# Layer 0 of a graph network: 44 gathered steps and 54 counted blocks instead of 48 and 50, with counted blocks spread in turns of their own

## The diff under test

A pass of the loop now holds ten turns, each with one counted block, and eight of them with a gathered step as well (`BODY`); five passes run. One turn stands ahead of the loop and three behind it, all with both. That gives 44 gathered steps and 54 counted blocks. Ten turns are thus of a counted block alone, with one transform in them, and no step is gathered beside them. The order of transforms and the waits are now indexed by a turn's own counters (`s` gathered, `m` counted, `n` both). The last gathered block and the last counted block are finished behind the last turn, one after the other. GpSimd's loop over the gathered steps is the same, with 44 instead of 48 steps; its look-up before layer 0 covers 54 counted blocks instead of 50.

```diff
+Turn = namedtuple("Turn", "s m n u v y s_half n_half h_half loads gathers then")
...
+    BODY = (1, 0, 1, 1, 1, 1, 0, 1, 1, 1)
+    BG, BH = sum(BODY), len(BODY)
+    BODIES = (NBK - 5) // (BG + BH)
+    LEAVE = NBK - 3 - BODIES * (BG + BH)
+    LAST = LEAVE // 2 - (1 - LEAVE // 2 % 2)
+    Q = 1 + BODIES * BG + LAST
     NH = NBK - 1 - Q
+    ALONE = NH - 1 - BODIES * BH - LAST
...
-        TURNS = Q + 1
-
-        def var_root(n):
-
-            return 4 * n + 2 if not isinstance(n, int) or n <= TURNS else 4 * TURNS + 2 + 2 * (n - TURNS)
-
-        def counted_root(n):
-
-            return var_root(n) + 3 if not isinstance(n, int) or n < TURNS else var_root(n) + 1
+        def turns_from(i, s, m, kinds, then):
+
+            out = []
+            for k, gathers in enumerate(kinds):
+                n = s + m
+                out.append(Turn(s=i * BG + s, m=i * BH + m, n=i * (BG + BH) + n, u=s % 2, v=m % 2, y=n % 2,
+                                s_half=i * (BG // 2) + s // 2, n_half=i * ((BG + BH) // 2) + n // 2,
+                                h_half=i * ((BG + BH) // 2) + (n - 1) // 2, loads=i * (BH // 2) + (m + 1) // 2 + 1,
+                                gathers=gathers, then=kinds[k + 1] if k + 1 < len(kinds) else then))
+                s, m = s + gathers, m + 1
+            return out
+
+        def body_turns(i):
+            return turns_from(i, 1, 1, BODY, BODY[0])
+
+        FIRST = turns_from(0, 0, 0, (1,), BODY[0] if BODIES else 1)[0]
+        LEAVING = turns_from(0, 1 + BODIES * BG, 1 + BODIES * BH, (1,) + (0,) * ALONE + (1,) * (LAST - 1), 0)
+
+        def spread_root_at(n):
+
+            return 2 * n + 2
...
-                def act_both(s, par, half, gathers, first=False):
-                    read_sums(0, s, 1 - par)
-                    if gathers:
-                        for j in range(J):
-                            stage(0, s + 1, 1 - par, j)
-                    if first:
+                def act_turn(now):
+                    root = spread_root_at(now.n)
+                    if now.gathers:
+                        read_sums(0, now.s, 1 - now.u)
+                        if not isinstance(now.s, int) or now.s + 1 < Q:
+                            for j in range(J):
+                                stage(0, now.s + 1, 1 - now.u, j)
+                    if now is FIRST:
                         cast_rows()
                     for f in range(FILLS):
-                        read_back(s, f)
-                        if f == 1 and not first:
-                            spread_root(var_root(s))
-                        if f == 3:
-                            deg_root(var_root(s) + 1)
-                        if f == 5 and not first:
-                            copy_hT(0, s * 2 - 1, 1)
-                        if f == 7:
-                            spread_root(var_root(s) + 2)
-                        if f == 13:
-                            copy_hT(0, s * 2, 0)
-                    deg_root(counted_root(s))
-                    if not first:
-                        emit_y(0, s * 2 - 1, 1, s - 1, copied=True)
-                    emit_y(0, s * 2, 0, s, copied=True)
-
-                act_both(0, 0, 0, True, True)
-                with act.Fori(0, Q // 2 - 1) as i:
-                    for u in range(2):
-                        act_both(i * 2 + 1 + u, 1 - u, i + u, True)
-                act_both(Q - 1, 1, Q // 2 - 1, True)
-                act_both(Q, 0, Q // 2, False)
-                for m in range(Q + 1, NH + 1):
-                    n = Q + m
-                    for f in range(FILLS if m < NH else 0):
-                        read_back(m, f)
-                        if f == 1:
-                            spread_root(var_root(m))
-                        if f == 5:
-                            copy_hT(0, n, n % 2)
-                    if m < NH:
-                        deg_root(counted_root(m))
-                    else:
-                        spread_root(var_root(m))
-                        copy_hT(0, n, n % 2)
-                    emit_y(0, n, n % 2, n // 2, copied=True)
+                        read_back(now.m, f)
+                        if f == 1 and now is not FIRST:
+                            spread_root(root)
+                        if f == 3 and now.gathers:
+                            deg_root(root + 1)
+                        if f == 5 and now is not FIRST:
+                            copy_hT(0, now.n - 1, 1 - now.y)
+                        if f == 7 and now.gathers:
+                            spread_root(root + 2)
+                        if f == 13 and now.gathers:
+                            copy_hT(0, now.n, now.y)
+                    deg_root(root + (3 if now.gathers else 1))
+                    if now is not FIRST:
+                        emit_y(0, now.n - 1, 1 - now.y, now.h_half, copied=True)
+                    if now.gathers:
+                        emit_y(0, now.n, now.y, now.n_half, copied=True)
+
+                act_turn(FIRST)
+                if BODIES:
+                    with act.Fori(0, BODIES) as i:
+                        for now in body_turns(i):
+                            act_turn(now)
+                for now in LEAVING:
+                    act_turn(now)
+                n, root = Q + NH, spread_root_at(Q + NH)
+                read_sums(0, Q, 1)
+                spread_root(root)
+                deg_root(root + 1)
+                copy_hT(0, n - 1, (n - 1) % 2)
+                spread_root(root + 2)
+                emit_y(0, n - 1, (n - 1) % 2, (n - 1) // 2, copied=True)
+                copy_hT(0, n, n % 2)
+                emit_y(0, n, n % 2, n // 2, copied=True)
...
-                def both(s, u, half, gathers, first=False):
+                def pe_turn(now):
+                    s, m, n, gathers = now.s, now.m, now.n, now.gathers
+                    more, first = not isinstance(m, int) or m + 1 < NH, now is FIRST
                     if first:
                         for j in range(J - 1):
-                            add_tiles(s, u, j, half, 0, K)
+                            add_tiles(s, now.u, j, now.s_half, 0, K)
                         pe.wait_ge(part_ready, 4 * PARTS)
-                    more = gathers or Q + 1 < NH
-                    if not first:
-                        pe.wait_ge(y_read[0], s * (2 * YC) - YC + 1)
-                    count_chunk(s, 0)
-                    pe.wait_ge(applied_read, s + 1)
-                    turn_block(0, s, u)
+                    else:
+                        pe.wait_ge(y_read[0], n * YC - YC + 1)
+                    count_chunk(m, 0)
+                    pe.wait_ge(applied_read, m + 1)
+                    if gathers:
+                        turn_block(0, s, now.u)
                     for k in range(1, CHUNKS):
-                        count_chunk(s, k)
+                        count_chunk(m, k)
                         if k == 3 and not first:
-                            pe.wait_ge(hT_ready[0], s * 2 - 1)
-                            turn_h(0, s * 2 - 1)
-                        if k == 6:
+                            pe.wait_ge(hT_ready[0], n - 1)
+                            turn_h(0, n - 1)
+                        if k == 6 and gathers:
                             if not first:
-                                pe.wait_ge(hT_ready[0], s * 2)
-                            turn_h(0, s * 2)
+                                pe.wait_ge(hT_ready[0], n)
+                            turn_h(0, n)
                         if gathers and k <= 6 and not first:
-                            add_tiles(s, u, (k - 1) // 3, half, *THIRDS[(k - 1) % 3])
-                    pe.wait_ge(block_read[0], s + 2)
+                            add_tiles(s, now.u, (k - 1) // 3, now.s_half, *THIRDS[(k - 1) % 3])
+                    if gathers:
+                        pe.wait_ge(block_read[0], s + 2)
                     if more:
-                        turn_slots(s + 1)
-                    apply_with_y(s, ([] if first else [(s * 2 - 1, 1)]) + [(s * 2, 0)], more,
-                                 (s, u, J - 1, half, 0, K) if gathers else None)
+                        turn_slots(m + 1)
+                    ys = ([] if first else [(n - 1, 1 - now.y)]) + ([(n, now.y)] if gathers else [])
+                    apply_with_y(m, ys, more, (s, now.u, J - 1, now.s_half, 0, K) if gathers else None)
 
                 turn_slots(0)
                 pe.wait_ge(tr_read, 4 * TG)
-                both(0, 0, 0, True, True)
-                with pe.Fori(0, Q // 2 - 1) as i:
-                    for u in range(2):
-                        both(i * 2 + 1 + u, 1 - u, i + u, True)
-                both(Q - 1, 1, Q // 2 - 1, True)
-                both(Q, 0, Q // 2, False)
-                for m in range(Q + 1, NH):
-                    n = Q + m
-                    pe.wait_ge(y_read[0], n * YC + 1)
-                    for k in range(CHUNKS):
-                        count_chunk(m, k)
```

(166 more changed lines are left out.)

## The program it belongs to

```python
h = jnp.maximum(_layernorm(x, axis=-1), 0.0)
x = x + _L0_gnn_ref(h, src, dst, 12500)      # layer 0
h = jnp.maximum(_layernorm(x, axis=-1), 0.0)
x = x + _L1_gnn_ref(h, edge_index, edge_type_65, ...)   # layers 1 and 2

# _L0_gnn_ref
h_src = src_emb * jnp.clip(out_deg, 1.0)[:, None] ** (-0.5)
agg = jax.ops.segment_sum(h_src[edge_src], edge_dst, num_segments=n_dst)
return agg * jnp.clip(in_deg, 1.0)[:, None] ** (-0.5)
# _rgcn_conv, for l in range(2)
mean = segment_sum(x[src], dst * 65 + edge_type) / maximum(cnt, 1.0)
out = einsum('nrd,rdk->nk', mean, W_r) + x @ W_root + b
```

## The kernel as it stood

| | us |
|---|---|
| median of 3 runs (13403.02 to 13415.17) | 13409.78 |
| the profiled execution's own time | 13414.33 |
| its span | 13412.5 |
| layer 0's first h_table gather starts | 623.9 |
| layer 0's last h_table gather starts | 3679.9 |
| layer 1's first y_table gather starts | 3817.1 |

### Its profile

How to read it: one execution, slowest core, us unless ns; L and a number is a source line. 1 busy time by engine, 2 the same in 40 slices (tenths; PEclk the granted TensorE clock), 3 DMA queues, 4 the chain that set the end, 5 groups by cost and what they waited for, 6 DMA issues and landing times.

```text
span 13412.5 us, 139478 instructions
## 1 busy us (share of the span) xinstructions
PE 5105.2 (38%) x38342; PEld 3597.3 (27%) x38637; DVE 5307.4 (40%) x19837; ACT 2353.1 (18%) x5994; POOL 8092.9 (60%) x8399
## 2 busy tenths in 40 slices
PE   3556666666643333333333333422222222222222
PEld 3444444444422212222222122211111111111111
DVE  6733333333345655555555556611111111111112
ACT  4733333433321111111111111100000000000000
POOL 7355555555546666666666666566666666666666
PEclk5666776677766565656656655655555555555555
DMA  2122222222223333333333333311111111111111
GB/s 73 36 79 87 84 90 86 87 84 90 90 106 122 119 116 117 122 120 118 122 115 122 115 115 123 128 30 24 24 24 24 24 24 24 24 24 24 24 24 32
DMA packets 487913, 1012.60 MB, mean 75 GB/s; under 512 B 193284, under 2 KB 238356, under 8 KB 487284
## 3 DMA queue, kind: packets, MB, share of 16 engines
q1 hardware_dynamic: 226100, 741.76, 14.7%
q0 software_dynamic: 261760, 270.20, 8.8%
HBM read 561.79 MB, written 452.87 MB: 76 GB/s over the span
## 4 chain that ended last, share of the span: by engine, by line
another core or an unknown queue 44%; DVE 30%; issue 11%; PE 10%; ACT 3%; DVEq 1%; SPq 0%; ACTq 0%; DMA 0%; POOL 0%; POOLq 0%
DVE w_raw L1471 9%; DVE onehot L1463 5%; DVE w_parts L1463 5%; PE y_ps L1104 5%; DVE same_more L1471 4%; PE block_ps L1189 3%; ACT scr L901 2%; DVE ystage L1426 2%; PE sums_ps L1156 1%; PE y_ps L1181 1%; ACT ystage L892 1%; DVE step_val L1476 0%; PE signs_ps L1181 0%; DVE w_room L1477 0%
## 5 line engine op out<-in xcount | busy, mean ns | idle before, releaser
L764 POOL DMA_INDIRECT rows<-y_table,idx_st x3234 | 3053.1, 944 | 1924.5 <-issue 1157.9
L764 POOL DMA_INDIRECT w_parts<-y_table,idx_st x3212 | 3034.3, 945 | 1693.5 <-issue 936.0
L764 POOL DMA_INDIRECT rows<-h_table,idx_st x1584 | 1700.8, 1074 | 1375.9 <-PE sums_ps L1156 722.6
L1532 DVE TENSOR_SCALAR rr<-rr 128x64 f32<-128x64 f32 x198 | 40.5, 205 | 4673.5 <-remote 4607.5
L1104 PE MATMUL y_ps<-scr,hT 128*128 128x512 bf16 (+1 forms) x2574 | 810.8, 472 | 2110.4 <-ACT hT L878 1147.9
L868 ACT ACTIVATE idx_st<-edges 128x11 int32 (+1 forms) x735 | 143.7, 211 | 8265.7 <-remote 7864.8
L1294 PE MATMUL sums_ps<-onehot,rows 128*64 128x64 f32 x6468 | 809.9, 288 | 1630.3 <-issue 1499.4
L1294 PE MATMUL sums_ps<-w_parts 128*64 128x64 f32 x6424 | 801.4, 285 | 1552.4 <-issue 1420.9
L892 ACT ACTIVATE ystage<-y_ps 128x512 f32<-128x512 f32 (+1 forms) x1782 | 987.1, 567 | 1720.0 <-PE y_ps L1104 783.5
L1294 PEld LDWEIGHTS sums_ps<-onehot,rows 128*64 128x64 f32 x6468 | 687.6, 197 | 1774.2 <-issue 1649.7
L1294 PEld LDWEIGHTS sums_ps<-w_parts 128*64 128x64 f32 x6424 | 676.8, 195 | 1699.9 <-issue 1542.0
(11 more groups left out here) (219 smaller groups left out, 7126.3 us busy)
## 6 DMA issues: line engine op xcount, KB each, us to landing
y_table<-ystage SPq DMA_DIRECT2D x396, 768.0 KB
edges<-key_row SPq DMA_DIRECT2D x198, 832.0 KB
y_table<-ystage SPq DMA_DIRECT2D x198, 608.0 KB
w_raw<-key_row SPq DMA_DIRECT2D x99, 832.0 KB
rows<-y_table,idx_st POOLq DMA_INDIRECT x3234
w_parts<-y_table,idx_st POOLq DMA_INDIRECT x3212
rows<-h_table,idx_st POOLq DMA_INDIRECT x1584
rr<-y_table SPq DMA_DIRECT2D x198, 64.0 KB, 1.8
```

The costliest lines, as they stand in the source:

```text
L764: pool.indirect_dma_start(out=rows_of(l, u)[:, j, k, 0:D], out_offset=None, in_=table, in_offset=bass.IndirectOffsetOnAxis(ap=idx_of(l, u, ...
```

## On the chip

The edit hardly moved the run time (+0.38%).

The changed kernel took 13450.19 us (median of 8 runs, 13439.66 to 13468.02), the kernel before 13400.98 us (median of 8, 13379.89 to 13415.17) beside it: a ratio of 1.0038, 95% interval 1.0027 to 1.0049. It is slower by about 49 us. The profiled execution of the changed kernel took 13449.65 us, with a span of 13447.8 us.

A forecast was written before the change was run, and what follows sets the result against it. It took layer 0's turns, lengthened by gathers beside them, as the bound: -9 us for turns, +10 end transforms, +5 histogram, -5 jumps, net about zero. Forecast 13410 us, 8 in 10 between 13370 and 13450.

The forecast's parts named there:

- Gathers fall inside their own turn, so a turn of its own behind one is quiet.: Layer 0 loop: a full turn exceeds a quiet one by 26 us because of gathers beside it; alone turns escape this.
- the sum: Layer 0, first to last mark (VectorE taking a counted block): 2675 + 37.5 + 315 = 3028 us, against 3037 before.
- 42 full turns at 63.7 us, 2675 us.: Layer 0 loop: 42 turns with gathers beside them keep the old kernel's 63.7 us each, 2675 us together.
- The forecast -9 us for all turns: Layer 0, first to last counted block taken by VectorE: 3028 us after the change against 3037 before.
- Look-up on GpSimd, "it then idles 186.3 us", 5 us.: Before layer 0: GpSimd searches four more blocks, then idles 186.3 us; only disturbing the histogram costs, an estimated 5 us.
- Two blocks to transform behind the last turn, 10 us.: End of layer 0's loop: two blocks instead of one are left to transform, about 10 us more.
- Fewer jumps back, 5 us less.: Layer 0 loop: the longer loop body has fewer jumps back, perhaps 5 us less.
- The other side: full turns shrink by 1.5 us each, 13347 us, or alone turns are disturbed, 13490 us.: Layer 0: gathers spread over quiet turns, saving 63 us (faster by over 0.2%: 0.26); or quiet turns take 40 us (slower: 0.20).

## Review

### Why the prediction was wrong

The main cause of the loss of 49 us: each of the ten full turns (a gathered step and a counted block together, with gathers beside them) ahead of an alone turn (a counted block alone) takes 6 to 7 us longer than the others (69.8 against 63.3 us), because the one-hots for the next gathered step, which VectorE had made in it, went to the alone turn. On another chip, where the kernel before takes 13391.93 us, the changed kernel took 13451.57 us, and with these one-hots put back and all else as changed 13396.51; the ten turns fell from 70.0 to 65.2 us there, the other full ones from 63.7 to 63.0.

- *Gathers fall inside their own turn, so a turn of its own behind one is quiet.* Right. The alone turns have no gather beside them and took 29.8 us each; 31 to 32 had been put in, so this was 17 us better than the sum.
- *42 full turns at 63.7 us, 2675 us.* This step failed. It took the length of a turn as a fixed quantity and asked only whether gathers run in it, not what else leaves a turn whose successor needs no gathered step. Measured 2724.2 us: ten at 69.8 and 32 at 63.3. The forecast -9 us for all turns came out at +23.7; against 63.7 us each the ten account for +61, the other full turns for -13, and the alone ones, against the sum, for -17. With the one-hots put back, on the other chip, all turns came out at -19.5 us.
- *Look-up on GpSimd, "it then idles 186.3 us", 5 us.* The mechanism was right (it does not end last but disturbs the histogram), the size was not: with four more blocks GpSimd's look-up ended about 31 us later (446.5 against 415.9 us) and the histogram of all edges 13.1 us later (615.2 against 602.1), on another chip 13.7 us. The 5 us had no row behind them; what the look-up disturbs is nearly half of its own added time. On a third chip, in the new code with the old 50 counted blocks, the first counted block was taken 12.4 us earlier than with 54.
- *Two blocks to transform behind the last turn, 10 us.* Right: 11.4 us; on another chip 11.3. In the changed kernel's first trace ScalarE waits 8.28 us there for a saved block of `y_table` before it can copy out the next.
- *Fewer jumps back, 5 us less.* Not seen. The new loop code with ten full turns and the old split took 0.9997 [0.9987, 1.0007] of the time before, although its end is about 10 us longer too (35.3 us from the last counted block taken to layer 1's first gather, against 24.9 and 25.0 in the kernel before on two other chips), so some microseconds may have come back in the turns; what from was not isolated. Behind the three jumps back the first turn of a pass took 62.7, 62.7 and 61.7 us there, against a mean of 61.2 in the loop.
- *The other side: full turns shrink by 1.5 us each, 13347 us, or alone turns are disturbed, 13490 us.* Neither happened: the other full turns shrank by 0.4 us, and the alone ones stayed quiet. (Ten alone turns of 40 us instead of 31.5 are 85 us more, which gives 13495 us.) The loss came from a third place that none of the rivals named.

Code loading was the strongest rival once the profile was known, since the loop of two turns had run without a code packet (none in turns 3 to 46) and the loop of ten loads two to four packets of 16 KB on one queue in every turn. It was ruled out as the cause by the kernel of the ten-turn loop with the old split of 48 and 50: it loads as many packets in layer 0 and took 0.9997 of the time before. The Trainium skill ("Runtime: NRT & Kernel Launch", section "Instruction fetch mechanics") says that code comes in blocks of 16 KiB and that crossing a block is mostly hidden, while a taken branch to code outside the window stalls; the trace agrees on the size on one queue (2.85 MB in 174 packets; on the other 3.01 MB in 368 are about 8 KB each), and the runs agree that the loading as a whole costs nothing to measure. What a branch costs by itself no run here isolates.

What stays open: by what way the missing one-hots lengthen the turn. Behind its slot cast (the cast of the indices looked up for the next counted block) VectorE makes that block's counting one-hots, and ahead of them the first 11 of the next gathered step, where it makes any. With these 11 ahead, a gather in the middle of GpSimd's second group of 11 takes 4.3 to 5.3 us, and TensorE gets to the last group's tiles 12 to 16 us behind the cast. In the changed kernel's ten turns without them the hold-up is split in pieces of 1.3 to 1.4 us, and TensorE gets there after 18 to 20 us; in the one of 70.0 us that was looked at closely ScalarE waits 3.02 us on the way for something that the profile does not name, and TensorE's granted clock over 10 us is 0.57 of full speed, mostly its lower level of 1.2 GHz. That level follows on a stretch of 4 us in which TensorE was busy for 1.01, so it may be an effect of the wait. The Trainium skill ("SBUF — State Buffer", section "SBUF: two separate sides", the warning on the "DVE blocks DMA" trap) states that GpSimd cannot write the descriptors of its gathers while VectorE runs an instruction in a two-port mode. The gather that takes 4.34 us instead of 0.94 beside VectorE's one-hots agrees with that in kind. But beside the same counting one-hots two gathers of the longer turn took only 1.26 and 1.38 us; which VectorE instruction holds a gather was not tried, nor why a gather held up in one piece goes with a shorter turn. Nor does the effect have one size: on the chip where the kernel before takes 13246 us it was 3.5 us a turn with the alone turns in pairs, and the one full turn ahead of an alone one behind the loop of full turns took 59.5 us, no longer than its neighbours. And with the one-hots put back the ten turns were still 2.2 us longer than the other full ones (65.2 against 63.0 us).

Also open is a difference between chips. Where the kernel before takes 13246 us, the kernel with the one-hots back was still 1.0031 of it, 44 us more. Against the old split in the same new code it lost 12.4 us ahead of the first counted block taken and 20.8 us in the turns. Of these, 14 lie in the ten turns ahead of an alone one (62.5 us against a mean of 61.1) and 7 in the other full ones (61.3). On that chip the changed kernel itself was not run, so what the one-hots are worth there is not known.

### What to carry to other kernels

When a turn of a software pipeline is split or left out, list what each engine does *for the next turn* in the turn ahead of it, and move only what must move: here the one-hots could have stayed, for they waited on nothing from the alone turn. (Even so nothing was won: with them put back the kernel was level with the one before.) A turn's length measured in a uniform loop holds only for turns with the same neighbours. And work that is off the path by its waits, like the look-up, can still cost time through the engines beside it: take that share from a stretch where both run.

### What the runs showed of the hardware

Taking work away from an engine that was idle most of the turn made the turn longer: VectorE is busy 16.00 us instead of 22.02 in the turns of 70.0 and 62.7 us, and this work put back gave 55 us of the kernel's time back. A turn with both kinds of block takes 63.7 us with 33 gathers beside it, at 0.94 us each, and 37.4 us without; how much of the 26 us is the gathers slowing other engines, and how much TensorE and GpSimd waiting for each other, was not separated. The loop of two turns ran without any code packet from turn 3 to turn 46, while the loop of ten had some in every turn, at no measurable cost. And two chips differed by 1.1% in the same kernel (13246 and 13392 us), and in what a change is worth.
